# Copying the dense columns in pieces of 126 rows, arranged as 7 shares of 18 rows

### What is the reference?

```python
B = sparse_features.shape[0]                      # 16384
emb = sparse_features.reshape(B, 26, 128)
gram = jnp.einsum('bfd,bgd->bfg', emb, emb)
interactions = gram[:, _IU, _JU]                  # upper triangle, 325 pairs
return jnp.concatenate([sparse_features, interactions, dense_features], axis=1)
```

### What does the change do?

The dense copy is no longer cut by the tiles of 128 rows. The first 16380 rows form 130 pieces of 126 rows; in each piece share a (of seven) holds the rows a, a+7, a+14 and so on, 18 of them, and the access pattern has the shares as its outermost dimension. Tile t's store is followed by piece t; the two pieces that are over, and the last four rows as a transfer of their own, are issued after the first eight loads. The semaphore's final count follows.

```diff
+SHARES = 7
...
-    dense_t = dense.rearrange("(t p) n -> t p n", p=P)
+
+    PIECE = SHARES * (P // SHARES)
+    pieces = batch // PIECE
+    extra = pieces - tiles
+    rest = batch - pieces * PIECE
+    assert extra >= 0 and rest > 0
+    dense_s = dense[0:pieces * PIECE].rearrange("(t b a) n -> t a b n", a=SHARES, t=pieces)
+    dense_out_s = out[0:pieces * PIECE, row_w:].rearrange("(t b a) n -> t a b n", a=SHARES, t=pieces)
...
+            def copy_dense(piece):
+                sp.dma_start(dense_out_s[piece], dense_s[piece]).then_inc(dense_copied, 16)
+
             def store(g, u):
                 sp.wait_ge(packed[u % 2], START + earlier(g, u) + 1)
                 sp.dma_start(out_t[g * SLOTS + u][:, 0:row_w], row_buf[:, u, :]).then_inc(stored[u], 16)
-                sp.dma_start(out_t[g * SLOTS + u][:, row_w:], dense_t[g * SLOTS + u]).then_inc(dense_copied, 16)
+                copy_dense(g * SLOTS + u)
...
             for u in range(SLOTS):
                 load(0, u, first=True)
+            for k in range(extra):
+                copy_dense(tiles + k)
+            sp.dma_start(out[batch - rest:, row_w:], dense[batch - rest:]).then_inc(dense_copied, 16)
...
-            sp.wait_ge(dense_copied, 16 * tiles)
+            sp.wait_ge(dense_copied, 16 * (pieces + 1))
```

### What does the profiler show before the change?

One profiled execution on the slowest core, in us unless ns is written; L12 is line 12 of the kernel. 1 busy time (PEld: TensorE's weight loads), 2 busy tenths in 40 slices (PEclk: granted clock), 3 DMA queues, 4 the chain that ended last, 5 costly groups with the idle time before them and its releaser, 6 DMA issues.

```text
span 1195.1 us, 82380 instructions
## 1 busy us (share of the span) xinstructions
PE 803.5 (67%) x36096; PEld 756.6 (63%) x36096; DVE 364.7 (31%) x513; ACT 566.7 (47%) x897; POOL 437.1 (37%) x3206
## 2 busy tenths in 40 slices
PE   4777776766776766666676676666666766676662
PEld 3667766666666766666576666666666666666562
DVE  1233333332333323232333223333222323222331
ACT  2555545544545544454444444444444444444442
POOL 1344433433343433433334333334333333333432
PEclk8899999989999899999988988889888889888997
DMA  9799999999999999999999999999999999999974
GB/s 393 291 397 410 416 418 419 421 423 424 423 421 422 419 410 407 395 403 391 403 398 388 395 371 403 402 370 389 372 403 399 369 376 385 384 402 392 378 315 199
DMA packets 55306, 466.03 MB, mean 390 GB/s; under 512 B 6144, under 2 KB 22528, under 8 KB 22528
## 3 DMA queue, kind: packets, MB, share of 16 engines
q1 hardware_dynamic: 55296, 465.92, 97.2%
HBM read 226.49 MB, written 247.79 MB: 397 GB/s over the span
## 4 chain that ended last, share of the span: by engine, by line
DMA 64%; PE 19%; POOL 5%; issue 4%; ACT 3%; DVE 2%; SPq 1%; POOLq 0%; DVEq 0%
DMA row_buf<-sparse_dram 48%; DMA out_dram<-row_buf 16%; PE turned_ps L139 11%; PE gram_ps L152 8%; POOL row_buf L251 5%; ACT emb_t L212 2%; DVE gram_rows L187 2%; ACT gram L221 1%; SPq L108 1%; SPq L107 0%; SPq L103 0%; DVE emb_t L182 0%; DVEq L186 0%; POOLq L248 0%; POOLq L48 0%
## 5 line engine op out<-in xcount | busy, mean ns | idle before, releaser
L251 POOL COPY row_buf<-gram_rows 128x25 f32<-128x25 f32 (+24 forms) x3200 | 436.4, 195 | 743.0 <-DVE gram_rows L187 743.0
L139 PE MATMUL turned_ps<-ident,row_buf 128*128 128x128 f32 x3328 | 482.0, 313 | 235.3 <-DMA row_buf<-sparse_dram 222.9
L139 PEld LDWEIGHTS turned_ps<-ident,row_buf 128*128 128x128 f32 x3328 | 449.9, 164 | 248.5 <-issue 247.9
L212 ACT COPY emb_t<-turned_ps 128x384 f32<-128x384 f32 (+1 forms) x640 | 343.3, 551 | 338.6 <-PE turned_ps L139 329.4
L152 PEld LDWEIGHTS gram_ps<-emb_t 128*32 128x32 f32 x32768 | 306.7, 109 | 171.2 <-issue 170.0
L152 PE MATMUL gram_ps<-emb_t 128*32 128x25 f32 x32768 | 321.6, 193 | 137.6 <-ACT emb_t L212 124.0
L221 ACT COPY gram<-gram_ps 128x400 f32<-128x400 f32 x256 | 222.3, 868 | 271.0 <-PE gram_ps L152 267.4
L182 DVE COPY emb_t<-turned_ps 128x384 f32<-128x384 f32 (+1 forms) x384 | 235.3, 633 | 259.6 <-PE turned_ps L139 249.2
L187 DVE STREAM_TRANSPOSE gram_rows<-gram 128x800 f32<-128x800 f32 x128 | 129.4, 1011 | 552.7 <-ACT gram L221 552.7
L212 ACT ACT_TABLE_LOAD x1 | 1.3, 1283 | 0.9 <-PEq L264 0.9
L198 DVE MEMSET emb_t<- 128x768 f32 x1 | 0.7, 698 | 1.3 <-PEq L264 1.3
## 6 DMA issues: line engine op xcount, KB each, us to landing
out_dram<-row_buf SPq DMA_DIRECT2D x128, 1826.5 KB, 28.2
row_buf<-sparse_dram SPq DMA_DIRECT2D x128, 1664.0 KB, 30.8
out_dram<-dense_dram SPq DMA_DIRECT2D x128, 64.0 KB
```

Source lines behind the costliest of these rows:

```text
L139: last = nc.tensor.transpose(at, row_buf[:, u, f * D:(f + 1) * D], ident[:, :])
L212: nc.scalar.copy(dst, src).then_inc(gathered[c % TBANKS], 1)
L251: last = nc.gpsimd.tensor_copy(row_buf[:, u, at:at + NL - f], gram_rows[u % 2][:, f, f + 1:NF])
```

### How long did it take before?

| what | value |
|---|---|
| time, median of 3 | 1198.76 us (1195.55 to 1202.03) |
| the profiled execution | 1196.88 us, span 1195.1 us |
| TensorE matmul busy | 803.5 us (67%) |
| ScalarE busy | 566.7 us (47%) |
| GpSimd busy | 437.1 us (37%) |
| VectorE busy | 364.7 us (31%) |
| DMA packets | 55306, of which 6144 are under 512 B |
| bytes moved | 466.03 MB, mean 390 GB/s |

### Faster or slower?

The edit cost 2.7% of the run time.

| | before | after |
|---|---|---|
| median | 1198.24 us (1195.55 to 1202.03, 4 runs) | 1230.21 us (1228.63 to 1233.31, 4 runs) |
| ratio | | 1.0267, 95% interval 1.0232 to 1.0302 |
| span of the profiled execution | 1195.1 us | 1228.5 us |

The change makes the kernel 2.7% slower, 32 us.

The account below looks back on a forecast made before the run. The prediction took the DMA transfers to bound the kernel, 16 engines at 97.2%. Early 9 to 22 us and late 0 to 20 us summed to about +20 us; it forecast 1217 us, 8 in 10 between 1172 and 1248.

Parts of the forecast that it names:

- That 7 shares mean 7 engines: In the dense copy: an outer dimension of 7 shares puts the copy on 7 DMA engines where 16 carried it.
- The price of a row: On the DMA engines: a 512-byte dense row costs 20 to 50 ns, so the seven engines gain 26 to 66 us.
- Early: Where engines run at their best rate, about 390 us of the span: the added work costs all of itself, 9 to 22 us.
- Late: Later in the span, rate already 8% lower, seemingly by a shared limit: the seven take a larger part, costing 0 to 20 us.
- The sum: Over the whole span: early and late costs together make about +20 us; two extra pieces at the start under 1 us.
- The other side: Late sag: slower engines among the nine, relieved of 1024 rows, save 30 us, giving 1170 us; faster had 0.3.

### Why was the prediction right?

The forecast was 1217 us (1172 to 1248), slower with a chance of 0.54; measured were 1230.21 us. The main cause: a copy whose outermost dimension is 7 runs on 7 of the 16 DMA engines, each of which then carries 2340 dense rows instead of 1024, and as every load and store is split over all 16, the slowest engine sets the pace. That engine is one of the seven. Two measurements show the cause. With 14 shares in the same pieces the kernel took 1204.7 us, 4 us over the kernel before instead of 32. And a further copy of 53760 bytes a tile, added to the kernel before, cost 111 us on seven engines and 36 us on sixteen, while SyncE was held as much in both.

- *That 7 shares mean 7 engines* was the step that no row proved. It holds: the packets under 512 B, one completion write for each engine of a transfer, fell from 6144 to 5010, which is 128 x 32 + 130 x 7 + 4. And from 130 to 220 us nine of a load's sixteen completions come within 0.8 us, the other seven 4 us later and more.
- *The price of a row, 20 to 50 ns, and so 26 to 66 us for the seven engines.* It holds. The packet records of the trace have 28 ns for a 512-byte row (37 us for 1316); without any dense copy the kernel was 35 us faster, 35 ns a row, and the 1170 rows between 14 and 7 shares cost 24 ns each.
- *Early, at the engines' best rate, the work costs all of itself, 9 to 22 us.* The number came, the way did not. The rate from 120 to 420 us fell from 421 to 391 GB/s, worth 23 us, but it did not fall by a row's price on each tile. It stayed at 422 GB/s to about 150 us and then dropped to its late value, which the kernel before reached only after 420 us. Behind it is one engine that trails the fifteen others. Before, the last completion of a load comes 13 us after the first from 220 to 290 us and 20.5 us after it from 430 us on, where the rate falls. With the dense rows on seven engines, this one among them, the delay is at its limit of 17 us by 220 us. That the early loss fits the sum so well is in part luck.
- *Late, 0 to 20 us, because a shared limit holds there.* The size is right, about 15 us from 420 to 1150 us, but the reason isn't borne out. The sag to 393 GB/s is there without any dense copy, and with more uneven work the late rate went on down, to 359 GB/s with the 7680-byte shares, so it is no fixed floor. Late, too, one engine trails: fifteen completions come within 2.3 us before and 3.5 us after, and the last 22 and 17 us after the first. This gives only part of the depth: before the sag the delay grew by some 3 us in 69 us, so the trailing engine alone would hold 421 GB/s to about 403 (an estimate), and 383 to 399 were measured. Why it trails, and what takes the rest, stays open.
- *The sum.* The middles of both ranges, 15.5 and 10 us, make 25.5 us, where the sum said 20 and the forecast of 1217 us has 18. Measured were 32 us, 23 early and 15 late less what the end gives back.
- *The other side: that slower engines among the nine set the tiles, and gain when relieved.* A slow engine there is, but not among the nine: the gap in the completions stands behind the ninth, so the last is one of the seven. The nine lost 1024 rows each and the time rose. The argument against this side, that a mean share of 0.98 leaves little room for idle neighbours, doesn't hold: the load's 13312-byte packets took 511 ns on average from 120 to 420 us and 553 ns from 600 to 1100 us, at medians of 501 and 498 ns, so a busy share also counts packets that are drawn out. The Trainium skill ("DMA: Bandwidth & Descriptors", section "Latency and other measured facts") calls engines 7 and 15 usually slower than the others, but for transfers issued from GpSimd, of which there are none here. The records don't name engines, so no run shows whether the one that trails here is either of them.
- *What the forecast didn't see* is that SyncE would be held: its wait for packed tiles fell from 710.5 to 136.4 us, and one store took 3.6 us to issue instead of 0.35. It looks like the cause in the chain of waits, with 24% of it, but by itself it isn't. When seventy 8-byte pieces a tile, five on each of fourteen engines, were added to the kernel before, SyncE was held as well (wait 253.2 us, dense copy 3.6 us to issue) and the kernel took 1185.6 us, 1% less than before. It has a part, though. With the dense copies issued by ScalarE and SyncE not held, the early rate stayed at 423 GB/s for 60 us longer; that makes about 7 of the 32 us, an estimate.

What stays open is why uneven work costs more than its own time. The seven engines' 37 us came out as 32 us with the dense rows, but the same 37 us as one 7680-byte piece a tile cost 111 us, and 16 us on all engines cost 36. Short rows with many descriptors may lose less because a held SyncE loads less far ahead; no run shows it.

### What carries over to other kernels?

Look at the outermost dimension of every transfer before its bytes: where the DMA engines are the limit, a side copy on fewer than 16 of them takes as long as its fullest engine, and the count of completion packets on the page tells how many took part. Count them again in every experiment: a pattern written as 7 x 10 rows in a row ran on 14 engines. A mean busy share near 1 does not say that the engines are even; the times of a transfer's single completions do. When a queue is held while it issues, find out what the hold costs by adding descriptors that carry nothing before calling it the cause. And don't move a copy on few engines to an engine that computes before you have measured how long a single issue holds it: here it was 8 to 9 us.

### What was not expected of the hardware?

- One DMA engine trails the fifteen others by up to 22 us in the kernel before, and by as much without any dense copy (21.4 us), and the rate falls when its delay stops growing.
- With 18 dense rows a tile on each of seven engines, ScalarE was held 8 to 9 us by single issues, and the kernel took 1256.2 us; with 8 rows on each of 16 the same move to ScalarE gave 1192.6 us, 0.5% less than before.
- An extra copy of seventy 8-byte pieces on fourteen engines made the kernel 1% faster (1185.6 for 1199.9 us) although it held SyncE. The mean granted clock of the profiled run was 0.935 for 0.907; whether as cause or effect wasn't tried.
- 53760 bytes more a tile between DRAM tensors, 1.5% more than the 3.64 MB of a tile, cost 3% spread over 16 engines and 9% on seven.
